# A decoder layer on eight cores: another order of the first tiles on VectorE, GpSimd and ScalarE, and a rope table loaded in two pieces

## The diff under test

Five things are done. VectorE's first list is reordered: the statistics of tile 1 now come behind the first rotation's multiplications instead of ahead of them, and the low part of the transposed tile 3 is written there, by VectorE. GpSimd no longer writes that low part, and joins the first rotation right after the low part of tile 2; its scales of tiles 1 and 2 come behind that, one on each side of the low part of the normed tile 0. ScalarE norms tile 1 behind the high part of the normed tile 0 instead of ahead of it. The rope table is loaded in two pieces, two tiles' rows where the whole table was loaded, and the other fourteen behind the loads of tile 3. The attention product, much later, is written as two halves of two chunks each, issued one right after the other in the same order as before.

```diff
-            load(rope_s[:, :, :, :], rope, "rope")
+            load(rope_s[:, :, 0:2, :], rope[:, :, 0:2, :], "rope")
             for t in range(RING, T):
                 load_xT(t)
                 if not own(t):
                     load_x(t)
+                if t == RING:
+                    load(rope_s[:, :, 2:T, :], rope[:, :, 2:T, :], "rope_rest")
...
             first_scale(0)
             pool.wait_ge(s["xTl_set"], 1)
             xT_lo(2)
-            first_scale(1)
-            xT_lo(3)
             for i in range(1, T + 1):
                 k_rope(i - 1)
                 if i == 1:
-                    first_scale(2)
+                    first_scale(1)
                 if i > 1 and tile(i + 2):
                     xT_lo(i + 2)
                 if i == 2:
                     first_scale(3)
                 x_lo(i - 1)
+                if i == 1:
+                    first_scale(2)
+                    pool.wait_ge(s["xTl_set"], 3)
...
-                if tile(i):
+                if i > 1 and tile(i):
                     first_norm(i)
                 x_hi(i - 1)
+                if i == 1:
+                    first_norm(1)
...
                 if t == 0:
                     dve.wait_ge(w_in["rope"], 16)
+                if t == 2:
+                    dve.wait_ge(w_in["rope_rest"], 16)
...
             x_statistics(0)
-            x_statistics(1)
             first_bias(0)
             k_centre(0)
             k_mul(0)
+            x_statistics(1)
+            dve.wait_ge(s["xTl_set"], 2)
+            dve.wait_ge(s["xTh_set"], 4)
+            dve.wait_ge(s["K_done"], 1)
+            split_lo(xTl[:, 0, :], xt[:, 0, :], xTh[:, 0, :], "xTl_set")
             x_statistics(2)
             first_bias(1)
             k_centre(1)
...
-            def attention_product(t):
+            def attention_half(t, n):
...
-                product(psO2[t % 2][:, :], chunk(qTh, t % RING), chunk(qTl, t % RING), rows(mh), rows(ml), DC,
-                        "ml_set" if t == 0 else None).then_inc(s["P2_done"], 1)
+                q_h, q_l = chunk(qTh, t % RING), chunk(qTl, t % RING)
+                for c in (2 * n, 2 * n + 1):
+                    if t == 0:
+                        pe.wait_ge(s["ml_set"], c + 1)
+                    last = product(psO2[t % 2][:, :], lambda _: q_h(c), lambda _: q_l(c), lambda _: mh[:, c, :],
+                                   lambda _: ml[:, c, :], 1, None, c == 0, c == DC - 1)
+                if n == 1:
+                    last.then_inc(s["P2_done"], 1)
...
-            attention_product(0)
-            attention_product(1)
+            attention_half(0, 0)
+            attention_half(0, 1)
+            attention_half(1, 0)
+            attention_half(1, 1)
```

More of the change, by code:

```diff
@@ L168, in decoder_kernel @@
         w_in = {n: sem(f"in_{n}") for n in
-                (*(f"{w}{c}" for w in ("wq", "wk") for c in range(DC)), "wv", "wo", "wa", "wp", "vp", "rhs", "rope",
+                (*(f"{w}{c}" for w in ("wq", "wk") for c in range(DC)), "wv", "wo", "wa", "wp", "vp", "rhs", "rope", "rope_rest",
                  "pos", "mask", "id", "cT", "cn")}
@@ L1532, in _ @@
             qn_transposes(1)
-            attention_product(0)
-            attention_product(1)
+            attention_half(0, 0)
+            attention_half(0, 1)
+            attention_half(1, 0)
+            attention_half(1, 1)
             qn_transposes(2)
             x1_transposes(0)
-            attention_product(2)
+            attention_half(2, 0)
+            attention_half(2, 1)
             qn_transposes(3)
@@ L1540, in _ @@
             score_product(0)
-            attention_product(3)
+            attention_half(3, 0)
+            attention_half(3, 1)
             score_product(1)
```

## The program it belongs to

```python
def attn(x, Wq, Wk, Wv, Wo):                 # x is already layer-normed
    q, k, v = split(x @ Wq), split(x @ Wk), split(x @ Wv)
    q, k = relu(rope(q)), relu(rope(k))      # r1 = x1*cos - x2*sin, r2 = x1*sin + x2*cos
    vk = einsum('bhke,bhkd->bhed', pad_ones(v), k)
    num = einsum('bhed,bhld->bhle', vk, q)
    return merge(num[..., :-1] / (num[..., -1:] + EPS)) @ Wo

x = x + attn(layernorm(x), Wq, Wk, Wv, Wo)
x = x + xattn(ctx, layernorm(x), W_a, W_p, V_p)   # local attention over ctx rows
x = x + int8_ffn(layernorm(x), rhs)
```

## Baseline

| | |
|---|---|
| time, median of 3 runs | 166.56 us (166.44 to 166.63) |
| profiled execution, its own time | 166.4 us |
| its span on the slowest core | 164.6 us (the eight cores: 164.0 to 164.6) |
| mean granted TensorE clock of that core | 0.995 |
| busy: TensorE / VectorE / GpSimd / ScalarE | 94% / 76% / 67% / 54% |
| the chain that ended last | TensorE 80%, DMA 5%, GpSimd 3%, VectorE 3%, ScalarE 2% |

### One profiled run, no edit

The page is one execution under the profiler, slowest core; times in us unless marked ns, Lnnn a source line. Parts: engine busy times, 40 slices in busy tenths (PEclk is TensorE's granted clock), DMA queues, the critical chain, the costliest instruction groups (busy, mean ns, idle before and its releaser), DMA issues.

```text
span 164.6 us, 2533 instructions; the slowest of 8 cores (164.0 to 164.6 us)
## 1 busy us (share of the span) xinstructions
PE 155.6 (94%) x738; PEld 121.5 (74%) x738; DVE 124.9 (76%) x242; ACT 88.3 (54%) x202; POOL 111.1 (67%) x141
## 2 busy tenths in 40 slices
PE   7999889999999999999999999999999979799990
PEld 7877578788888888888888889787876858683330
DVE  0469899999999999999999583552678235589953
ACT  3554666776556586536244945052325146498850
POOL 1016999999999999998739574091893333074980
PEclk9999999999999999999999999999999999999998
DMA  6999992079897988930001000600000000000113
GB/s 160 203 296 328 315 291 68 2 223 204 263 202 96 334 320 225 204 117 0 4 2 3 0 0 4 60 3 0 0 0 4 0 0 0 0 0 4 65 66 127
DMA packets 11335, 17.26 MB, mean 105 GB/s; under 512 B 2793, under 2 KB 3433, under 8 KB 11322
## 3 DMA queue, kind: packets, MB, share of 16 engines
q1 hardware_dynamic: 11322, 17.10, 38.3%
HBM read 16.05 MB, written 1.05 MB: 104 GB/s over the span
## 4 chain that ended last, share of the span: by engine, by line
PE 80%; DMA 5%; SPq 3%; POOL 3%; DVE 3%; ACT 2%; issue 2%; ACTq 0%; DVEq 0%; POOLq 0%
PE bank L1238 61%; DMA xt<-in_x_T 5%; PE bank L1452 3%; PE bank L1404 2%; PE bank L1393 2%; PE bank L1330 2%; PE bank L1471 2%; SPq L270 1%; PE bank L1494 1%; SPq L281 1%; PE bank L1417 1%; POOL R L407 1%; PE bank L1515 1%; POOL R L399 1%; ACT R L543 1%
## 5 line engine op out<-in xcount | busy, mean ns | idle before, releaser
L1238 PE MATMUL bank<-wkh,R 128*128 128x512 f32 x152 | 50.9, 398 | 1.2 <-DVE R L849 1.0
L1238 PE MATMUL bank<-R 128*128 128x512 f32 x192 | 47.4, 395 | 1.0 <-POOL R L407 1.0
L1238 PEld LDWEIGHTS bank<-R 128*128 128x128 f32 x192 | 35.8, 188 | 9.7 <-issue 1.9
L1238 PEld LDWEIGHTS bank<-wkh,R 128*128 128x128 f32 x152 | 28.5, 188 | 8.7 <-POOL R L399 1.3
L1238 PE MATMUL bank<-wkl,R 128*128 128x512 f32 x76 | 29.7, 391 | 0.0
L407 POOL TENSOR_TENSOR R<-xn,R 128x512 fp32r<-128x512 f32 x16 | 21.2, 1324 | 2.9 <-ACT R L543 2.9
L399 POOL TENSOR_TENSOR R<-xt,R 128x512 fp32r<-128x512 f32 x14 | 18.1, 1296 | 4.1 <-ACT R L543 4.0
L928 DVE SCALAR_TENSOR_TENSOR R<-kr,R 128x512 fp32r<-128x512 f32 x16 | 17.0, 1061 | 4.1 <-ACT R L587 4.1
L864 DVE SCALAR_TENSOR_TENSOR bank<-wsum,st,bank 128x512 f32<-128x512 f32 x20 | 14.9, 747 | 5.1 <-PE bank L1238 5.0
L376 POOL TENSOR_TENSOR st<-st,consts 128x1 f32<-128x1 f32 x24 | 17.2, 717 | 2.2 <-ACT st L563 1.4
L390 POOL TENSOR_TENSOR kr<-kT 128x256 f32<-128x256 f32 x16 | 13.0, 811 | 6.5 <-DVE kT L872 6.5
(11 more groups left out here) (153 smaller groups left out, 278.1 us busy)
## 6 DMA issues: line engine op xcount, KB each, us to landing
xt<-in_x_T SPq DMA_DIRECT2D x16, 256.0 KB, 5.8
x_own<-in_x SPq DMA_DIRECT2D x8, 256.0 KB, 6.5
xin<-in_x SPq DMA_DIRECT2D x8, 256.0 KB, 4.6
stage_k<-in_wk SPq DMA_DIRECT2D x4, 256.0 KB, 5.4
stage_q<-in_wq SPq DMA_DIRECT2D x4, 256.0 KB, 7.1
stage_k<-in_wa_T SPq DMA_DIRECT2D x4, 256.0 KB, 5.8
wv_s<-in_wv SPq DMA_DIRECT2D x4, 256.0 KB, 5.3
stage_q<-in_rhs_T SPq DMA_DIRECT2D x4, 256.0 KB, 8.2
```

Of the source, the lines that this page charges most:

```text
L1238: last = pe.matmul(ps, a(c), m(c), start=opens and c == 0 and k == 0, stop=closes and c == n - 1 and k == 2)
```

## Expected

The prediction took TensorE's waits on GpSimd's list before the first key sum as the bound, at most 1.3 us to win. The middle gain gave 166.56 - 0.6 = 166.0 us, range 165.5 to 166.6.

## On the chip

Slower: a run takes 1.3% more time than it did.

| | before | after |
|---|---|---|
| time, median of 4 runs each | 166.59 us (166.44 to 167.21) | 168.98 us (168.22 to 169.12) |
| profiled execution, its own time | 166.4 us | 169.12 us |
| its span on the slowest core (the eight cores) | 164.6 us (164.0 to 164.6) | 167.3 us (164.7 to 167.3) |
| mean granted TensorE clock of that core | 0.995 | 0.986 |
| busy: TensorE / VectorE / GpSimd / ScalarE | 94% / 76% / 67% / 54% | 94% / 75% / 66% / 53% |

The kernel is slower: the ratio after to before is 1.0127, with an interval of 1.0087 to 1.0167, which is 2.4 us between the medians. The busy shares say nothing of it; the waits do.

A forecast was written before the change was run, and what follows sets the result against it.

The forecast's parts named there:

- TensorE waits 1.0 us for GpSimd's normed low part and 0.3 us for that of tile 3, and no more than 1.3 us can be won.: Before about 21 us, TensorE's only two waits in the stretch the change touches; at most 1.3 us can be won.
- GpSimd's normed low part will be done near 18.5 to 19.1 us.: At the start, GpSimd ends normed tile 0's low part by then, which leaves the first key sum to VectorE.
- VectorE's low part of the first keys moves from 19.19 to 19.4 or 20.0, and the first key sum starts 0.3 to 0.95 us earlier, 0.6 us in the middle.: At the start, VectorE pays a 0.69 us split, perhaps waiting for GpSimd, yet the first key sum comes before 21.16 us.
- What is won at the start passes through to the end, because the tail starts off TensorE's last key sums.: From about 21 us to the key stage's end TensorE never waits, so the start's gain, 0.6 us, reaches the total time.
- The halved attention product counts as zero.: In the attention product, much later than the start, the two halves change no order and count as zero.
- The other side: VectorE loses to GpSimd, now without idle time, and the first key sums wait longer.: At the start, the first two key sums wait 0.4 us longer than before, giving 167.0 us; chance of slower 0.08.

## Looking back

### Why the prediction was wrong

**The main cause of the outcome.** The change took an instruction off GpSimd's list at the start, and some 135 us later that let a GpSimd addition of 1.26 us get ahead of a VectorE sum of 0.30 us. Before the change the sum went first, by 0.20 us. After it the addition goes first, by 0.10 us, the sum lasts 1.27 us instead of 0.30, and TensorE waits 1.0 to 1.1 us for its last attention transpose on all eight cores. The order was turned by GpSimd's subtraction ahead of that addition, which starts 0.81 us after the start of the VectorE sum that it waits for, where it had started 1.12 us after it. That this is the cause is shown from both sides. The changed kernel with one idle GpSimd instruction put back took 167.28 us, 0.9995 of the kernel before (0.9964 to 1.0026): the loss is gone. The kernel before, with one needless GpSimd wait instruction taken out and nothing of the change in it, took 169.0 us, 1.0105 of itself unchanged (1.0079 to 1.013), with a wait of 1.1 us on six cores and 0.7 us on two. And the changed kernel with the addition made to wait for the sum took 1.0012 of the kernel before (0.9989 to 1.0036).

Point by point:

- *TensorE waits 1.0 us for GpSimd's normed low part and 0.3 us for that of tile 3, and no more than 1.3 us can be won.* The waits were there. As a bound on the gain it stood.
- *GpSimd's normed low part will be done near 18.5 to 19.1 us.* Where tile 0's statistics started as early as on the core that was read (10.68 us after, 10.65 before) it was done at 19.01: right. On the slowest core, where they started at 11.85 us, it was done at 20.18.
- *VectorE's low part of the first keys moves from 19.19 to 19.4 or 20.0, and the first key sum starts 0.3 to 0.95 us earlier, 0.6 us in the middle.* On that early core the low part started at 20.02 and the first key sum at 20.75 us, 0.41 us earlier than 21.16: within the range, though not for the reason given. The split waited for nothing; VectorE waited, 0.59 us, for GpSimd's scale of tile 1, which the change had put behind the joining of the rotation and which the sum left out. As a gain in time this step failed. The first key sum came 10.05 to 10.10 us behind tile 0's statistics on all eight cores, and these started later in this execution (10.52 to 11.96 us, against 10.23 to 11.15 before; on three cores VectorE waited for the load of the tile). So the first key sum started at 20.60 to 22.03 us, against 20.62 to 21.23 before, and the medians are equal, 21.11 and 21.10. That they started later is not shown to be the change's doing. The two runs of the changed kernel with the order in the tail put right, at 1.0012 and 0.9995 of the kernel before, show no gain either; the interval of the first, from 0.9989 on, shuts out 0.6 us.
- *What is won at the start passes through to the end, because the tail starts off TensorE's last key sums.* This step failed, and decided the sign. Its first half held: from the first key sum to the VectorE sum ahead of that subtraction it took 128.8 to 128.9 us on all eight cores, and 128.8 before. But it took what follows as a fixed length. From that VectorE sum to the end it was 14.5 to 14.8 us before the change, and after it 15.2 to 15.4 us on six cores and 16.6 and 16.7 us on the two with a lower clock. This length depends on which of two engines comes first, by 0.1 to 0.2 us, and a shorter list on one of them decided it. Nothing in the prediction bears on that, so the direction was missed for a cause that it did not weigh.
- *The halved attention product counts as zero.* It does: alone it took 1.0002 of the kernel before (0.9982 to 1.0022). The split rope table was not run alone, but the two runs with the order in the tail put right contain it.
- *The other side: VectorE loses to GpSimd, now without idle time, and the first key sums wait longer.* A VectorE instruction did lose to a GpSimd instruction, but in the tail, at 153 us; the rival was named for the wrong stage, and its 167.0 us fell short of the 168.98 measured.

What stays open: the wait is 1.1 us, the loss 2.4 us. In the profiled execution the slowest core lost 2.7 us: 0.8 us ahead of the first key sum, 0.6 us that cores at full clock lost in the tail too, and 1.3 us found only on cores with a lower granted clock. The slowest core ran at a mean granted clock of 0.60 from 156 to 160 us, right behind the wait; another core with the same wait kept 1.00 there. Mean clocks of 0.984 to 0.986 stand in three of the four runs of the changed kernel and in two of the four of the kernel before with one wait instruction taken out, and in none of the 78 executions, run along with the experiments, of kernels without the wait. So this dip goes with the wait, but why it takes some cores and not others no run shows. Nor is it needed for a loss. With one wait instruction taken out of the kernel before, two of the four executions took 168.87 and 168.63 us on slowest cores at 0.997 and 0.994; and with four fillers in the wait, in place of one, the time stayed at 169.2 us, in one execution 169.0 with every core at 0.993 or above. Shown is that both the wait and the whole loss go when the order is put right.

### What to carry to other kernels

Where two engines that hold each other up come within some tenths of a microsecond of one another, the order is luck, and any change to a list, even an instruction that does nothing, can turn it: look in the trace for a short VectorE instruction with two SBUF inputs close to a long GpSimd one, and fix the order with a wait. When a kernel changes by more than the change can explain, put the two traces' engines side by side, counted from a common event, and find the first instruction that takes longer, however far it lies from the edit. And when a step is moved behind another in an engine's list, look for who waits for it: GpSimd's scale of 0.8 us cost VectorE 0.59 us of idle time, and VectorE's centring and multiplications (19.07 to 21.18 us on the slowest core) stood behind that, ahead of what TensorE waited for.

### What the hardware showed that was not expected

- An instruction's place in its engine's list can have a price. In each of the eight kernels profiled here GpSimd's subtraction starts 1.10 to 1.13 us after the start of the VectorE sum that it waits for if 192 instructions stand ahead of it, and 0.81 to 0.83 us if 191 do, whatever was done elsewhere. VectorE has the like: one small instruction starts 0.21 to 0.22 us after the one ahead of it, and 0.44 to 0.46 us in every kernel whose list has three instructions more there. That a 0.3 us hold stays at a fixed place, and falls behind the 1.04 us of the subtraction when the list is one shorter, is inferred from these pairs; what the engine does at that place no run shows. The Trainium skill, "Runtime: NRT & Kernel Launch", section "Instruction fetch mechanics", states that each engine's instructions come in blocks, and that the cost of going from one to the next is mostly hidden. Whether the holds are such a thing isn't shown here; with the hold at that place the kernel was no slower, and with the hold gone from there it took 1% longer.
- A held VectorE instruction shows no wait in the trace. The weighted sum has no idle time ahead of it; it is only longer, 1.27 us for 0.30. Such a lock is found by comparing durations of the same instruction, not by looking at waits.
